# LightGCN scores: the bias term carried as one more row of the transposed ratings, user terms transposed from duEW, and one pair of tiles stored in one piece

## The diff under test

The term of gcn_b is no longer added to duEW by GpSimd. One more row, the 126th (index IC = 125), is appended to Z[:, 0, :], holding gb, and to chunk 0 of RT, holding degree * du of each user; the product over 126 rows then adds the term. The scaled degrees are transposed by TensorE in two groups (pairs 0 to 5, pairs 6 and 7), copied to SBUF by VectorE, and written into the row of RT by ScalarE's DMA queue. users_own transposes duEW itself; for pairs 0 to 3 it stands in the first stage and starts the sum, for pairs 4 to 7 it stands at the head of their propagate. RT now holds 125 items with no zero rows, loaded as 112 rows for each pair, and the other 13 rows in one transfer for pairs 0 and 1 and one for pairs 2 to 7; item_places and its tile spread are gone. The item features lie in one tile X instead of XT and XN. Pair 6 of the scores is stored by one transfer instead of three.

```diff
@@ -34,9 +35,11 @@
     IC = ITEMS // CH
     HALF = ITEMS // 2
     ONE = 32
-    STRIPES, STEP = P // ONE, IC // 4
+    STRIPES = P // ONE
+    EVEN = IC // 16 * 16
     FIRST, LATE = 2, TILES - 3
     GROUPS = [(0,), (1,), (2, 3), (4, 5), (6,), (7,)]
+    ROW_PAIRS = (6, 2)
...
-        XT = sb("XT", [P, CH // 2 * P])
-        XN = sb("XN", [P, HALF])
+        X = sb("X", [P, CH // 2, IC + 1])
...
-        sdeg = sb("sdeg", [P, TILES])
+        sdeg = [sb(f"sdeg{n}", [P, 2, k]) for n, k in enumerate(ROW_PAIRS)]
+        rows = [sb(f"rows{n}", [2 * k, P]) for n, k in enumerate(ROW_PAIRS)]
         duEW = sb("duEW", [P, TILES, H])
-        bS = sb("bS", [P, TILES, H])
-        Q = sb("Q", [P, TILES, H])
-        spread = sb("spread", [P, IC])
...
@@ -141,29 +143,35 @@
             sp.dma_start(FT[:, :], item_feat_T).then_inc(s_feat, 16)
             for t in range(6, TILES):
                 load(t)
-            sp.dma_start(spread[:, :], item_places).then_inc(s_spread, 16)
-            for j in range(PAIRS):
-                sp.dma_start(RT[:, j, :, :, :], ratings_T[j]).then_inc(s_RT[j], 16)
-
-            for j in range(PAIRS - 2):
+            def load_turned(j):
+                sp.dma_start(RT[0:EVEN, j, :, :, :], ratings_T[j, 0:EVEN]).then_inc(s_RT[j], 16)
+
+            def load_rest(n, first, last):
+
+                sp.dma_start(RT[EVEN:IC, first:last, :, :, :],
+                             ratings_T[first:last, EVEN:IC].rearrange("j p c s u -> p j c s u")).then_inc(s_rest[n], 16)
+
+            load_turned(0)
+            load_rest(0, 0, 2)
+            load_turned(1)
+            load_rest(1, 2, PAIRS)
+            for j in range(2, PAIRS):
+                load_turned(j)
+
+            for j in range(PAIRS - 1):
                 for s in range(2):
                     sp.wait_ge(s_Y[s], 2 * j + 2)
                 sp.dma_start(Y_dram[:, 2 * j:2 * j + 2, :],
                              Y[:, 2 * j * ITEMS:(2 * j + 2) * ITEMS]).then_inc(s_stored, 16)
-            for j in (PAIRS - 2, PAIRS - 1):
-                first, middle = 2 * j * ITEMS, 2 * j * ITEMS + HALF
-                for s in range(2):
-                    sp.wait_ge(s_Y[s], 2 * j + 1)
-                    at = first + 3 * HALF * s
-                    sp.dma_start(Y_rows[:, at:at + HALF], Y[:, at:at + HALF]).then_inc(s_stored, 16)
-                if j < PAIRS - 1:
-                    for s in range(2):
-                        sp.wait_ge(s_Y[s], 2 * j + 2)
-                    sp.dma_start(Y_rows[:, middle:middle + ITEMS], Y[:, middle:middle + ITEMS]).then_inc(s_stored, 16)
+            first, middle = 2 * (PAIRS - 1) * ITEMS, 2 * (PAIRS - 1) * ITEMS + HALF
+            for s in range(2):
+                sp.wait_ge(s_Y[s], 2 * PAIRS - 1)
+                at = first + 3 * HALF * s
+                sp.dma_start(Y_rows[:, at:at + HALF], Y[:, at:at + HALF]).then_inc(s_stored, 16)
             sp.wait_ge(s_Y[1], 2 * PAIRS)
             sp.dma_start(Y_rows[:, middle + HALF:middle + ITEMS],
                          Y[:, middle + HALF:middle + ITEMS]).then_inc(s_stored, 16)
-            sp.wait_ge(s_stored, 16 * (PAIRS + 5))
+            sp.wait_ge(s_stored, 16 * (PAIRS + 3))

         def scores_out(j, x, s):

...
@@ -179,10 +187,6 @@
                 nc.scalar.activation(Y[:, t % 8 * ITEMS:(t % 8 + 1) * ITEMS], R[:, t, :], ACT.Identity,
                                      accum_out=rsum[:, t:t + 1]).then_inc(s_rsum, 1)

-            act.wait_ge(s_X, 1)
-            act.wait_ge(s_fw, 1)
-            nc.scalar.activation(XN[:, :], PB[B_X][:, 0:HALF], ACT.Identity, bias=FW[:, H:H + 1]).then_inc(s_XN, 1)
-
             def propagated(g):
                 first, k = GROUPS[g][0], len(GROUPS[g])
...
@@ -196,12 +200,22 @@
                 nc.scalar.activation(scores_out(j, x, 0), PB[SLOTS[n % 3][0]][:, 0:HALF], ACT.Copy,
                                      scale=du[:, 2 * j:2 * j + 1]).then_inc(s_Y[0], 1)

+            def placed(n):
+
+                k, first = ROW_PAIRS[n], sum(ROW_PAIRS[:n])
+                act.wait_ge(s_rows, n + 1)
+                for s in range(2):
+                    nc.scalar.dma_start(RT[IC:IC + 1, first:first + k, 0, s, :],
+                                        rows[n][k * s:k * s + k, :]).then_inc(s_placed[n], 16)
+
+            placed(0)
             act.wait_ge(s_du, PAIRS)
             act.wait_ge(s_rsum, TILES)
             propagated(0)
             act.wait_ge(s_V3, 1)
             nc.scalar.activation(Vo[:, :], V3[:, :], ACT.Identity, bias=gb).then_inc(s_Vo, 1)
             propagated(1)
+            placed(1)
             evict(0, 0)
             evict(0, 1)
             propagated(2)
...
@@ -245,39 +259,23 @@

             def degrees_scaled(n):

-                tiles = slice(8 * n, 8 * n + 8)
-                pool.wait_ge(s_du, 4 * n + 4)
-                nc.gpsimd.tensor_tensor(sdeg[:, tiles], rdeg[:, tiles], du[:, tiles], ALU.mult).then_inc(s_sdeg, 1)
-
-            def biased(n, first, k):
-
-                tiles = slice(first, first + k)
-                nc.gpsimd.tensor_tensor(bS[:, tiles, :], gb_row.unsqueeze(1).to_broadcast([P, k, H]),
-                                        sdeg[:, tiles].unsqueeze(2).to_broadcast([P, k, H]),
-                                        ALU.mult).then_inc(s_bS, 1)
-                pool.wait_ge(s_bS, n + 1)
-                nc.gpsimd.tensor_tensor(Q[:, tiles, :], bS[:, tiles, :], duEW[:, tiles, :],
-                                        ALU.add).then_inc(s_Q, 1)
-
-            for j in range(4):
+                k, first = ROW_PAIRS[n], sum(ROW_PAIRS[:n])
+                tiles = slice(2 * first, 2 * first + 2 * k)
+                pool.wait_ge(s_du, first + k)
+                nc.gpsimd.tensor_tensor(sdeg[n][:, :, :], rdeg[:, tiles].rearrange("p (j s) -> p s j", s=2),
+                                        du[:, tiles].rearrange("p (j s) -> p s j", s=2), ALU.mult).then_inc(s_sdeg, 1)
+
+            for j in range(ROW_PAIRS[0]):
                 inverse_roots(j)
                 scaled(j)
             degrees_scaled(0)
-            for j in range(4, PAIRS - 1):
+            for j in range(ROW_PAIRS[0], PAIRS - 1):
                 inverse_roots(j)
                 scaled(j)
             inverse_roots(PAIRS - 1)
             pool.wait_ge(s_cdeg, 1)
             nc.gpsimd.tensor_tensor(di[:, :], cdeg[:, :], half_neg[:, 0:CH], ALU.pow).then_inc(s_di, 1)
-            pool.wait_ge(s_small, 16)
-            pool.wait_ge(s_sdeg, 1)
-            pool.wait_ge(s_duEW, PAIRS - 1)
-            biased(0, 0, 4)
-            biased(1, 4, 4)
             degrees_scaled(1)
-            pool.wait_ge(s_sdeg, 2)
-            pool.wait_ge(s_duEW_last, 1)
-            biased(2, 8, 8)

         @block.vector
...
@@ -300,20 +298,25 @@
                 dve.wait_ge(s_R[t], 16)
             nc.vector.reduce_sum(grown, R[:, FIRST:FIRST + 2, :].rearrange("p t (b i) -> p b i t", b=2),
                                  AX.X).then_inc(s_grown, 1)
+            dve.wait_ge(s_small, 16)
+            nc.vector.tensor_copy(X[:, :, IC], gb.to_broadcast([P, CH // 2])).then_inc(s_gb, 1)
             dve.wait_ge(s_fw_mm, 1)
             nc.vector.tensor_copy(FW[:, :], PB[B_X][:, 0:H + 1]).then_inc(s_fw, 1)
             added(4)
             added(5)
             dve.wait_ge(s_X_mm, 1)
             dve.wait_ge(s_fw, 1)
-            items = PB[B_X][:, 0:HALF]
-            nc.vector.tensor_scalar(XT[:, :].rearrange("p (c a r) -> p c a r", a=STRIPES, r=ONE),
-                                    bass.AP(items.tensor, items.offset,
-                                            [list(items.ap[0]), [IC, CH // 2], [STEP, STRIPES], [1, ONE]]),
+            nc.vector.tensor_scalar(X[:, :, 0:IC], PB[B_X][:, 0:HALF].rearrange("p (c i) -> p c i", i=IC),
                                     FW[:, H:H + 1], None, ALU.add).then_inc(s_X, 1)
             for t in range(6, LATE):
                 added(t)

+            def rows_out(n):
+                k = ROW_PAIRS[n]
+                dve.wait_ge(s_rows_mm, n + 1)
+                nc.vector.tensor_copy(rows[n][:, :], PB[B_X][0:2 * k, 0:P]).then_inc(s_rows, 1)
+
+            rows_out(0)
             dve.wait_ge(s_cs_mm, 1)
             nc.vector.transpose(csum[:, :, :].rearrange("p k q -> p (k q)"),
                                 PB[B_CS][:, 0:CH * ONE]).then_inc(s_csum, 1)
...
@@ -326,13 +329,14 @@

             dve.wait_ge(s_di, 1)
             dve.wait_ge(s_XT, 1)
-            nc.vector.tensor_tensor(Z[:, :, :].rearrange("p (b c) h -> p c b h", b=2),
-                                    PB[B_XT][:, 0:CH * H].rearrange("p (c b h) -> p c b h", b=2, h=H),
-                                    di[:, :].rearrange("p (b c) -> p c b", b=2).unsqueeze(3)
-                                    .to_broadcast([P, CH // 2, 2, H]), ALU.mult).then_inc(s_Z, 1)
+            nc.vector.tensor_tensor(Z[0:IC + 1, :, :].rearrange("p (b c) h -> p c b h", b=2),
```

(115 more changed lines are left out.)

## What the kernel has to compute

```python
# R (2048 x 750), user_emb (2048 x 64), item_feature_matrix (750 x 128), all float32
d_u = clip(1.0 + R.sum(axis=1), 1e-08) ** -0.5
d_i = clip(1.0 + R.sum(axis=0), 1e-08) ** -0.5
item_feats = item_feature_matrix @ feat_w + feat_b
fu = d_u[:, None] * user_emb
fi = d_i[:, None] * item_feats
support_u = d_u[:, None] * (fu + R @ fi)
support_i = d_i[:, None] * (fi + R.T @ fu)
y = (support_u @ gcn_w + gcn_b) @ (support_i @ gcn_w + gcn_b).T      # 2048 x 750
```

## Where the time went without the edit

| what | before |
| --- | --- |
| median of the runs | 58.06 us (58.02 to 58.1) |
| the profiled execution: its own time, its span | 58.5 us, 56.3 us |
| TensorE (PE) busy | 46.9 us, 83% of the span |
| ScalarE (ACT) busy | 28.0 us, 50% |
| VectorE (DVE) busy | 26.6 us, 47% |
| GpSimd (POOL) busy | 17.4 us, 31% |
| SyncE's queue of transfers | 19.59 MB, 88.1% of 16 engines |
| read, written in device memory | 13.64 MB, 6.14 MB |
| mean granted clock of TensorE | 0.975 of full |

### Profiler output for the unedited kernel

How to read it: one execution, slowest core, us unless ns; L and a number is a source line. 1 busy time by engine, 2 the same in 40 slices (tenths; PEclk the granted TensorE clock), 3 DMA queues, 4 the chain that set the end, 5 groups by cost and what they waited for, 6 DMA issues and landing times.

```text
span 56.3 us, 1014 instructions
## 1 busy us (share of the span) xinstructions
PE 46.9 (83%) x371; PEld 25.6 (45%) x371; DVE 26.6 (47%) x41; ACT 28.0 (50%) x57; POOL 17.4 (31%) x37
## 2 busy tenths in 40 slices
PE   3999989478939699999999999999999999990000
PEld 3224673332313324457795565646556757640000
DVE  0000059994999893324993700880069057084000
ACT  4419129674999999500053602880269156184000
POOL 2000620737187668699999000000000000000000
PEclk9999999999999999999999999999999999999955
DMA  0799999999999999999999999989942995969950
GB/s 0 139 413 391 394 377 412 407 405 409 394 397 414 394 414 420 431 397 419 432 437 423 423 428 406 421 341 409 422 175 102 418 414 208 405 243 382 374 200 7
DMA packets 6052, 19.84 MB, mean 352 GB/s; under 512 B 800, under 2 KB 1696, under 8 KB 6048
## 3 DMA queue, kind: packets, MB, share of 16 engines
q1 hardware_dynamic: 5904, 19.59, 88.1%
q10 hardware_dynamic: 144, 0.19, 0.9%
HBM read 13.64 MB, written 6.14 MB: 351 GB/s over the span
## 4 chain that ended last, share of the span: by engine, by line
PE 54%; DMA 16%; SPq 10%; DVE 3%; issue 3%; POOL 2%; ACT 0%; POOLq 0%
PE PB L447 20%; PE PB L466 18%; DMA R<-ratings 16%; PE PB L382 10%; SPq L130 7%; DVE Y L352 3%; PE PB L432 3%; PE PB L391 3%; POOL du L237 1%; PE PB L424 1%; SPq L141 1%; SPq L138 1%; SPq L135 1%; SPq L134 1%; POOL duEW L243 1%
## 5 line engine op out<-in xcount | busy, mean ns | idle before, releaser
L179 ACT ACTIVATE Y<-R 128x750 f32<-128x750 f32 x16 | 13.3, 829 | 6.2 <-DMA R<-ratings 5.7
L352 DVE TENSOR_SCALAR Y<-PB,du 128x375 f32<-128x375 f32 x16 | 9.7, 609 | 11.7 <-PE PB L466 11.5
L382 PE MATMUL PB<-R,duEW 128*64 128x375 f32 x64 | 11.6, 489 | 2.7 <-POOL duEW L243 2.7
L447 PE MATMUL PB<-RT,Z 128*64 128x128 f32 (+1 forms) x144 | 11.7, 312 | 0.0
L196 ACT ACTIVATE Y<-PB,du 128x375 f32<-128x375 f32 x16 | 9.2, 574 | 3.2 <-PE PB L466 2.6
L447 PEld LDWEIGHTS PB<-RT,Z 128*64 128x64 f32 x144 | 8.5, 137 | 3.7 <-issue 2.1
L190 ACT COPY U<-PB 128x128 f32<-128x128 f32 (+1 forms) x6 | 1.8, 301 | 13.2 <-PE PB L432 13.2
L292 DVE TENSOR_TENSOR PB<-PB,R 128x750 f32<-128x750 f32 x8 | 7.6, 946 | 0.6
L382 PEld LDWEIGHTS PB<-R,duEW 128*64 128x64 f32 x64 | 4.0, 135 | 8.3 <-POOL duEW L243 4.9
L466 PE MATMUL PB<-Vo,U 64*128 64x375 f32 x32 | 6.8, 501 | 0.0
L466 PE MATMUL PB<-Vs,U 64*128 64x375 f32 x32 | 6.5, 482 | 0.0
(11 more groups left out here) (42 smaller groups left out, 29.6 us busy)
## 6 DMA issues: line engine op xcount, KB each, us to landing
RT<-ratings_T SPq DMA_DIRECT2D x8, 768.0 KB, 16.5
R<-ratings SPq DMA_DIRECT2D x16, 375.0 KB, 8.3
scores<-Y SPq DMA_DIRECT2D x6, 750.0 KB, 4.4
scores<-Y SPq DMA_DIRECT2D x5, 187.5 KB, 3.3
FT<-item_feat_T SPq DMA_DIRECT2D x1, 375.0 KB, 7.4
scores<-Y SPq DMA_DIRECT2D x1, 375.0 KB, 2.9
WET<-weights_emb_T SPq DMA_DIRECT2D x1, 320.0 KB, 4.2
WET<-weights_emb_T SPq DMA_DIRECT2D x1, 256.0 KB, 5.0
```

The costliest lines, as they stand in the source:

```text
L179: nc.scalar.activation(Y[:, t % 8 * ITEMS:(t % 8 + 1) * ITEMS], R[:, t, :], ACT.Identity, accum_out=rsum[:, t:t + 1]).then_inc(s_rsum, 1)
L352: nc.vector.tensor_scalar(scores_out(j, x, 1), PB[SLOTS[n % 3][1]][:, 0:HALF], du[:, 2 * j + 1:2 * j + 2], None, ALU.mult).then_inc(s_Y[1], 1)
L382: last = nc.tensor.matmul(PB[B_G][H * b:H * b + H, 0:HALF], duEW[:, t, :], R[:, t, b * HALF:(b + 1) * HALF], start=(t == 0), stop=(t == TI ...
L447: nc.tensor.matmul(bank[H * s:H * s + H, at:at + k * P], Z[:, c, :], RT[:, first:first + k, c, s, :], start=(g < 2 and c == 0), stop=False ...
```

## Expected

It took TensorE's in-order work from 18.78 us until the last scores near 50 us as the bound, then the stores; TensorE gains 0.4 us, the tail loses about 0.5 us: no change, 58.1 us, range 57.4 to 58.9 us.

## Timing with the edit

Slower: a run takes 15.2% more time than it did.

The changed kernel took 68.17 us (median of 11 runs, 66.87 to 69.96) against 58.22 us for the kernel before (10 runs). The ratio is 1.152, with a 95% interval of 1.144 to 1.161; it is taken from each kernel's fast executions alone (those within 1.5% of its fastest), and so is smaller than that of the medians, 1.171. The profiled execution took 68.62 us with a span of 66.6 us, against 58.5 and 56.3 us before.

A forecast was written before the change was run, and what follows sets the result against it.

The forecast's parts named there:

- No product waits for R^T, so its loads are worth little.: Loads of R^T: they shrink and the places go, 0.24 MB in all, but no product waits, so little gain.
- Some 4 us for two small transfers should do, even in a full queue.: Copies into R^T's 126th row: issued by ScalarE at 22.9 us, read near 27.7 us, last in propagate(0).
- the strongest way to be slower: Copied rows land behind queued R^T loads; TensorE stalls about 1.5 us in propagate(0): 59.4 us; over 2% slower 0.11.
- The last matmul comes 0.4 us earlier.: TensorE's chain: 0.89 us of transposes leave, two degree transposes enter at about 0.2 us each; net 0.4 us earlier.
- 0.1 us of the moved transposes stick out: Before 18.78 us: transposes of pairs 0 to 3 fit TensorE's 0.45 us wait for duEW, except perhaps 0.1 us.
- The two transposes of the degrees: New in TensorE's chain, ahead of the last column sums and after propagate(0): about 0.2 us each.
- The tail loses about 0.5 us.: End of kernel: pair 6's first 375 KB join the last burst, about 0.9 us more, partly given back; net 0.5 us.
- the 0.3 us that I granted for longer rows: Pair 6's store in the tail: longer rows give back some 0.3 us of the last burst's added 0.9 us.

## Afterwards

### Why the prediction was wrong

The prediction was no change, 58.1 us within 57.4 to 58.9; the kernel took 68.17 us. The main cause is the way R^T is loaded. One transfer of 128 partitions for each pair became one of 112 partitions, plus two transfers of 13 neighbouring partitions. Splitting the loads of the kernel before like this (112 and 16 rows), and changing nothing else, took it to 73.4 us in one run; giving the changed kernel its 128-partition transfers back, without the copies into the 126th row, took it to 58.9 us.

- **"No product waits for R^T, so its loads are worth little."** This is the step that failed. I counted bytes (0.24 MB fewer) and took the rate of 400 GB/s for given. The rate fell to 174 GB/s between 22 and 34 us and 251 between 34 and 46 us, with all engines shown as busy, and R^T took 30.2 us (20.4 to 50.6) instead of 17.0. The slack that I relied on was small: before, R^T of pairs 2 and 3 landed at 30.0 us and was used at 31.4; now it landed at 41.1 us, and its product started 10.0 us later, of the 10.3 us that the span grew. The stores stand in the same queue behind R^T, so they came late too.
- **What makes the 13-row transfers slow is the destination.** The source is not it: 128-partition transfers from the same unpadded tensor ran at 424 GB/s, and the padded tensor of the kernel before, split like this, was slow as well. Written to every ninth partition, the 13 rows added 2.9 us to a kernel that loads 112 rows alone; written to partitions 112 to 124 they added 6.7 us. These are single runs, all without the copies, and both figures hold 1.7 us of a product at the lower clock. R^T of pairs 2 and 3 landed at 34.5 us without the 13 rows, at 36.6 us with them spread, and at 40.4 us with neighbours. With neighbours the rate was 103 GB/s between 28 and 32 us, spread it was 265 GB/s (27 to 33 us). The Trainium skill, "SBUF — State Buffer", section "Door 1: The DMA port swizzle", says that all transfers reach SBUF by 16 ports, each serving a fixed set of eight partitions. By its formula partitions 112 to 124 belong to four of them, and those at every ninth place to 13. My estimate from its figure for all ports, 435 GB/s, is 109 GB/s for four ports. The traces are near it, though other packets ran in between: 103 GB/s without the copies, 116 in the same stretch of the changed kernel, and 97 in the slowest slices with 16 rows.
- **The 112-partition transfers** ran at 244 GB/s with nothing else beside them. The kernel that loads these rows alone took 62.6 us in one run, 3.7 us more than the one with 128 partitions, though it carries 12.5% less of R^T. The Trainium skill, "DMA: Bandwidth & Descriptors", section "The descriptor swizzle", says that in a 128-partition transfer each engine writes to one port of its own. The 423 GB/s before fit that. That with 112 rows, seven for each engine, neighbours meet on one port is my reading of these two sections. No run here shows which engine writes which row, so the reason for just 244 GB/s stays argued.
- **"Some 4 us for two small transfers should do, even in a full queue."** Wrong as well. Issued at 22.9 and 24.2 us, they ran between 31.3 and 33.3 us, and TensorE waited 5.9 us for them. But the kernel without them took 69.3 us in one run, no less than with them: there TensorE waited 4.0 us for R^T of pair 1 and 3.0 us for that of pairs 2 and 3. So the wait for the copies is not what set the end. I had named such a stall as the strongest way to be slower, 1.5 us long and priced at 59.4 us; it happened, at four times the length. No kernel had the copies beside 128-partition loads, so how long they take there stays open.
- **"The last matmul comes 0.4 us earlier."** Not borne out. In the profiled executions with R^T in 128 rows and without the copies, TensorE's last work ended at 49.47 and 49.44 us, against 49.46 us before. The transposes of pairs 0 to 3 did leave the second stage, but the product of pairs 2 and 3 began some 0.35 us later than before, where by my sum it should have begun at the same time. I had let 0.1 us of the moved transposes stick out; in one of the two traces all 0.37 us of those of pairs 2 and 3 are on the chain, and in the other TensorE stands still for 0.37 us before the last aggregation. The two transposes of the degrees took 0.21 and 0.20 us, as estimated. With pair 6 in three pieces such a kernel did take 0.993 of the time before (0.986 to 0.999), 0.4 us less, but in the traces the gain lies behind the last scaling, where 4.5 us are left instead of 4.9. Why is open; that it equals my 0.4 us is luck.
- **"The tail loses about 0.5 us."** Right in mechanism and too small: storing pair 6 whole took the kernel with 128 rows from 0.993 to 1.010, about 1.0 us. Between 49 and 51 us it moved 135 GB/s instead of 323. My sum was loose as well: 375 KB at 400 GB/s are 0.96 us, and less the 0.3 us that I granted for longer rows that is nearly 0.7 us, not 0.5. No run shows these 0.3 us.

With rates as before, the time would have been at the upper edge of the predicted range (58.9 us for the kernel with 128 rows, without the copies); the sum lacked the term that decided.

### What to carry to other kernels

Here a load's rate hung on which partitions it wrote, so a change of its partition count was a change of rate, and not of bytes alone. After splitting or trimming a load, look at GB/s in its stretch, as the busy share stays at 100%. Padding 125 rows to 128 costs 2.4% more bytes and kept 424 GB/s; 112 rows ran at 244 and 13 neighbouring rows at 103. When such loads share a queue with the stores, the stores come late with them. And before calling a load free because nothing waits for it, look at how long before its use it lands: here it was 1.4 us.

### What the runs showed of the hardware that I had not expected

- A 6,144-byte packet took 234 ns in 128-partition transfers, about 400 ns in 112-partition ones and 900 to 1,000 ns while 13 or 16 neighbouring rows were written. All of this counts as busy time of the engines.
- Two copies of 6 KB in all on another queue were used by TensorE 10.4 us after the second was issued, with the transfer engines busy with such packets. The last two copies, of 2 KB in all and issued from 38.4 us on, ran between 44.2 and 45.4 us, beside 112-partition loads alone.
- A starved TensorE can pay twice: after a wait of 3.0 to 5.2 us, the product of pairs 2 and 3 took 4.50, 4.50 and 4.97 us in three of the kernels, with the lower clock granted for most of it, and 2.7 to 2.8 us at the full clock in the others. Two of these had waited 1.4 and 2.5 us for it.
